# A two-layer attention and mixture network on 8 cores: plain fp32 column tiles in layer 0, gate columns first in the mixtures, reordered loads, dummy matmuls, and a split last group

## The diff under test

- Layer-0 self-attention: transposed probabilities are copied once, in fp32, by ScalarE (every third unit) or VectorE, and not split; the value products are plain fp32 matmuls, each into a strip of 32 output rows. Scores are issued one unit ahead.
- Layer-0 cross-attention: keys and values of the context come from plain fp32 products whose two halves go to the two halves of the output rows; the key products move into the end of self-attention. Scores are plain fp32 matmuls of 64 columns that give queries by keys directly; the products of values and output weights are plain fp32 in two 64-row halves, so those weights (`x0_o`) are no longer split. The zero-padded tiles and their clears go. The last group is computed in two token halves.
- Mixtures: expert and gate columns form a product of their own, ahead of the base columns; small weights are split in the stage before (`mixture_parts`); routing goes tile by tile with one comparison fewer.
- Loads: one constant tile in place of five, the first weight chunk issued ahead of it, and six raw weight buffers in place of four.
- Layer-1 cross-attention: the third key tile takes two passes in place of three; the clears by GpSimd go; the splits of the last weights are ordered otherwise.
- Dummy matmuls (`spin`) are put before and between steps of the boundaries and at the start.

```diff
...
+def spin(k, bank, n):
+
+    for _ in range(n):
+        k.nc.tensor.matmul(bank[:].rearrange("p (a n) -> p a n", n=P), k.uniform[:],
+                           k.uniform[:].unsqueeze(1).to_broadcast([P, KT, P]), start=True, stop=True)
...
-    CHUNKS, RAW, SPLIT = 4, 4, 4
+    CHUNKS, RAW, SPLIT = 4, 6, 4
...
+    def load_first(self, sp):
+        sp.dma_start(self.raw[:, 0, 0:1], self.batches[0][1][:, 0:1]).then_inc(self.first, 16)
...
-        for dst, src in ((cols[:, 0:NCH], a["a0_bq"]), (cols[:, NCH:NCH + 1], a["a0_bkv"]),
-                         (cols[:, NCH + 1:], a["stack"]), (k.ident[:], a["identity"]), (caus_f[:], a["causal4"])):
-            sp.dma_start(dst, src).then_inc(m.cst, 16)
+        w.load_first(sp)
+        sp.dma_start(k.first[:], a["first"]).then_inc(m.cst, 16)
...
+    def by_act(u):
+
+        return u % 3 == 0
+
+    def copied(pe, u):
+
+        on_act = sum(by_act(i) for i in range(u + 1))
+        if on_act:
+            pe.wait_ge(m.out_act, on_act)
+        if u + 1 - on_act:
+            pe.wait_ge(m.out_dve, u + 1 - on_act)
...
-                for bank, rows, cols_ in strip_parts(qt, c):
-                    last = nc.scalar.activation(oh[rows, c, cols_], bank, ACT.Copy)
-                last.then_inc(m.o_hi, 1)
-        w.split_high(act, "x0_q1", 3)
...
+            if 5 <= u < UB + 5 and not by_act(u - 5):
+                i = u - 5
+                dve.wait_ge(m.t_ready, i + 1)
+                if i >= 2:
+                    dve.wait_ge(m.o_ready, i - 1)
+                nc.vector.tensor_copy(pt[:, i % 2], TB[i % 2][:].rearrange("p (n q) -> p n q", q=P)).then_inc(
+                    m.out_dve, 1)
...
-                last = products(nc, out, [(vdh[:, kt, odd], vdl[:, kt, odd], pth[:, u % 2, kt::kts],
-                                           ptl[:, u % 2, kt::kts])], start=v in (0, 2) and kt == 0,
-                                stop=v in (1, UN - 1) and kt == kts - 1, cover=True)
+                for i in range(n):
+                    odd, strip = divmod(j + i, STRIPS)
+                    last = nc.tensor.matmul(OB[qt][strip * STRIP:(strip + 1) * STRIP, 0:P], vd[:, kt, odd],
+                                            pt[:, u % 2, i * kts + kt], start=odd == 0 and kt == 0,
+                                            stop=odd == 1 and kt == kts - 1, skip_group_check=True)
...
+            if u < 4:
+                spin(k, TB[1], 2)
+            if u + 1 < UB:
+                scores(u + 1)
...
+            if u in (UB - 4, UB - 2):
+                pe.wait_ge(m.st_out, 2 * NCH)
+                context_keys(pe, (u - UB + 4) // 2)
...
+        names = [f"x0_{'kv'[which]}{i}" for i in range(HALVES)]
+        if kts[0] == 0:
+            pe.wait_ge(k.cst_in, k.CST)
+            for name in names:
+                w.wait_raw(pe, name)
+        for kt in kts:
+            for i, name in enumerate(names):
+                last = nc.tensor.matmul(bank[half_rows(i), :], k.craw[:, kt], w.raw_chunk(name, kt), start=kt == 0,
+                                        stop=kt == KT - 1)
+        if kts[-1] == KT - 1:
+            last.then_inc(ready, 1)
+
...
+    def scores(pe, u):
+        pe.wait_ge(m.qt_out, PAIRS * (u + 1))
+        if u == 0:
+            pe.wait_ge(m.kt_out, 1)
+            pe.wait_ge(m.vt_out, 1)
+        else:
+            pe.wait_ge(m.scaled, u)
+        for h in range(PER):
+            for t in range(NT):
+                at = (t * PER + h) * CTX
+                last = nc.tensor.matmul(SB[:, at:at + CTX], qT[:, h, t * P:(t + 1) * P],
+                                        kT[:, u % QUARTER, u // QUARTER], start=True, stop=True)
+        last.then_inc(m.s_ready, 1)
+
+    def values(pe, u):
+        w.wait_raw(pe, f"x0_o{u}")
+        for i in range(PAIRS):
+            for j in range(2):
+                last = nc.tensor.matmul(UB[i][half_rows(j), :], vT[:, u % QUARTER, u // QUARTER],
+                                        w.raw_chunk(f"x0_o{u}", 2 * i + j), start=True, stop=True)
+            last.then_inc(m.u_ready, 1)
...
+            if u < LAST:
+                query(pe, u + 1, 0)
+                scores(pe, u)
+            else:
+                project(pe, u - 2, 0)
+                for t in range(NT):
+                    last_score(pe, t)
+                project(pe, u - 2, 1)
             if u:
                 probabilities(pe, u - 1)
-            if u + 1 < X0_GROUPS:
-                query(pe, u + 1, 0)
-
-            pe.wait_ge(m.qt_lo, PAIRS * (u + 1))
-            if u == 0:
-                pe.wait_ge(m.kt_lo, 1)
-            else:
-                pe.wait_ge(m.t_lo, u)
-            for i in range(PAIRS):
-                last = products(nc, TB[:, i * S:(i + 1) * S], [
-                    (kph[:, u, at:at + P], kpl[:, u, at:at + P], qth[:, 2 * i + j], qtl[:, 2 * i + j])
-                    for j, at in ((0, CTX), (1, 0))])
-            last.then_inc(m.st_ready, 1)
-            if u + 1 < X0_GROUPS:
+            values(pe, u)
+            if u < LAST:
                 query(pe, u + 1, 1)
-            pe.wait_ge(m.st_out, u + 1)
-            for t in range(NT):
-                for i in range(PAIRS):
-                    last = nc.tensor.transpose(SB[:, (t * PAIRS + i) * P:(t * PAIRS + i + 1) * P],
-                                               sT[:, i, t * P:(t + 1) * P], k.ident[:])
-            last.then_inc(m.s_ready, 1)
-            if u:
-                project(pe, u - 1)
-
-            w.wait(pe, f"x0_o{u}")
-            if u == 0:
-                pe.wait_ge(m.vt_lo, 1)
-            for i in range(PAIRS):
-                terms = []
-                for j, at in ((0, CTX), (1, 0)):
-                    wh, wl = w.parts(f"x0_o{u}", 2 * i + j)
-                    terms.append((vph[:, u, at:at + P], vpl[:, u, at:at + P], wh, wl))
-                products(nc, UB[i][:], terms).then_inc(m.u_ready, 1)
-        probabilities(pe, X0_GROUPS - 1)
-        project(pe, X0_GROUPS - 1)
+            if 0 < u < LAST - 1:
+                for t in range(NT):
+                    project(pe, u - 1, t)
+        for t in range(NT):
+            project(pe, LAST - 1, t)
+            last_probabilities(pe, t)
+        for t in range(NT):
+            project(pe, LAST, t)
...
     def ahead(u):
 
-        last = X0_GROUPS - 1
-        if u + 2 <= last:
-            return [f"x0_q{u + 2}", f"x0_o{u + 1}"]
-        return [f"x0_o{last}", "f0_w"] if u == last - 1 else ["a1_k", "a1_v"]
+        if u + 2 < LAST:
+            return [f"x0_q{u + 2}"]
+        return [f"x0_q{u + 2}", "f0_w"] if u + 2 == LAST else ["a1_k"]
...
-        for t in (kph, kpl, vph, vpl):
-            last = nc.gpsimd.memset(f32(t[:]), 0.0)
-        last.then_inc(m.zeroed, 1)
...
+    def high(act, i):
+        raw, rounded, _ = splits[i]
+        act.wait_ge(loaded, 64)
+        nc.scalar.activation(rounded[:], raw[:], ACT.Copy).then_inc(m.w_hi, 1)
+
+    def low(pool, i):
+        raw, rounded, rest = splits[i]
+        pool.wait_ge(m.w_hi, i + 1)
+        nc.gpsimd.tensor_tensor(rest[:], raw[:], f32(rounded[:]), ALU.subtract).then_inc(m.w_lo, 1)
...
+    def top_two(dve, t):
+
+        LINKS = 6
+        at = t * LINKS
+        dve.wait_ge(m.exp_done, t + 1)
+        own = e[:, t].unsqueeze(2).to_broadcast([P, NE, NE])
+        other = e[:, t].unsqueeze(1).to_broadcast([P, NE, NE])
+        nc.vector.tensor_tensor(diff[:, t], other, own, ALU.subtract).then_inc(m.link, 1)
+        dve.wait_ge(m.link, at + 1)
+        nc.vector.tensor_tensor(more[:, t], diff[:, t], floor[:], ALU.is_gt).then_inc(m.link, 1)
+        dve.wait_ge(m.link, at + 2)
+        nc.vector.tensor_reduce(over[:, t], more[:, t], AX.X, ALU.add).then_inc(m.link, 1)
+        dve.wait_ge(m.link, at + 3)
+        nc.vector.scalar_tensor_tensor(rank[:, t], over[:, t], 1.5, e[:, t], ALU.is_lt, ALU.mult).then_inc(m.link, 1)
+        dve.wait_ge(m.link, at + 4)
+        nc.vector.tensor_reduce(total[:, t:t + 1], rank[:, t], AX.X, ALU.add).then_inc(m.link, 1)
+        dve.wait_ge(m.link, at + 5)
+        nc.vector.reciprocal(inv[:, t:t + 1], total[:, t:t + 1]).then_inc(m.link, 1)
+        dve.wait_ge(m.link, at + LINKS)
...
+        spin(k, spare, 9 if thresholded else 3)
+        norm.transpose(pe, 0)
+        spin(k, spare, 3 if thresholded else 2)
+        pe.wait_ge(small.made, 2)
+        head(0).then_inc(m.head_ready, 1)
+        if tiles > 1:
+            norm.transpose(pe, 1)
+        w.wait(pe, weights)
+        base(0)
+        if tiles > 1:
+            head(1).then_inc(m.head_ready, 1)
+            raise_weighted(0)
+            base(1)
+            up(0)
...
-        nc.gpsimd.memset(f32(pth[:, :, 2]), 0.0)
-        nc.gpsimd.memset(f32(ptl[:, :, 2]), 0.0)
-        nc.gpsimd.memset(f32(vh[:, 2]), 0.0)
-        nc.gpsimd.memset(f32(vl[:, 2]), 0.0).then_inc(m.zeroed, 1)
...
+            w.split_low(pool, ahead(p)[0], ahead(p)[1] - 1)
...
```

(106 more changed lines are left out.)

739 lines of the change are left out of this document (378 added, 361 removed).

## What the kernel has to compute

```python
# layer 0 (self-attention with head size 16 and one k/v head; causal)
weights = softmax(where(causal, q @ k1.T / sqrt(16), -inf))
attn = (weights @ v1) @ wo_w.T + wo_b
# layer 0 (cross-attention: 32 heads of 128, 8 k/v groups, 64 context rows per core; RMS-normed q and k)
probs = softmax(rmsnorm(h @ Wq.T) @ rmsnorm(c @ Wk.T).T * scale + mask)
y = (probs @ (c @ Wv.T)) @ Wo.T
# layer 0 mixture: top 2 of 8 experts, rank 16
probs = softmax(x @ W_gate.T); top_p, top_i = top_k(probs, 2); top_p /= sum(top_p)
y = x @ W_base.T + b_base + ((x @ A) * route(top_p, top_i)) @ B
# layer 1: self-attention and cross-attention (32 heads of 128, 4 k/v groups), and a mixture with
w = max(softmax(x @ W_gate.T) - 0.125 * sigmoid(x @ W_thr + b_thr), 0); w /= sum(w)
y = x @ W_base.T + b_base + 2 * ((x @ A) * w) @ B
# after each of the six: x = layernorm(x + y)
```

## Where the time went without the edit

| | |
|---|---|
| time, median of 3 runs | 567.57 us (566.86 to 567.9) |
| profiled execution, slowest core (core 5), span | 582.5 us |
| spans of the cores in it | 559.7 to 582.5 us |
| busy: TensorE | 509.5 us (87%) |
| busy: VectorE, ScalarE, GpSimd | 331.2, 325.6, 349.7 us |
| chain that ended last | TensorE 53%, GpSimd 17%, VectorE 13%, ScalarE 8%, issue 7% |
| HBM read, over the span | 66.80 MB, 115 GB/s |

### Its profile

One profiled execution on the slowest core, in us unless ns is written; L12 is line 12 of the kernel. 1 busy time (PEld: TensorE's weight loads), 2 busy tenths in 40 slices (PEclk: granted clock), 3 DMA queues, 4 the chain that ended last, 5 costly groups with the idle time before them and its releaser, 6 DMA issues.

```text
span 582.5 us, 8615 instructions; the slowest of 8 cores (559.7 to 582.5 us)
## 1 busy us (share of the span) xinstructions
PE 509.5 (87%) x2950; PEld 437.0 (75%) x2950; DVE 331.2 (57%) x677; ACT 325.6 (56%) x876; POOL 349.7 (60%) x304
## 2 busy tenths in 40 slices
PE   3778797979999997658998999999779999999964
PEld 3667672657788886545997899998658999999953
DVE  2478756476888886574347555546653344343433
ACT  2789852465666666231385766666702465555630
POOL 2387637167777778564078768777920265555762
PEclk9999999899999999776999899999998888888875
DMA  7941206342444444421006243244420354444000
GB/s 209 282 138 72 74 1 216 129 160 78 146 145 147 140 143 145 145 68 59 20 1 217 75 145 127 92 145 144 144 74 1 98 192 145 145 151 170 42 1 19
DMA packets 12828, 67.62 MB, mean 116 GB/s; under 512 B 2672, under 2 KB 3184, under 8 KB 5232
## 3 DMA queue, kind: packets, MB, share of 16 engines
q1 hardware_dynamic: 12784, 67.06, 34.3%
HBM read 66.80 MB, written 0.26 MB: 115 GB/s over the span
## 4 chain that ended last, share of the span: by engine, by line
PE 53%; POOL 17%; DVE 13%; ACT 8%; issue 7%; DMA 1%; SPq 1%; POOLq 0%; ACTq 0%; DVEq 0%
PE bank L54 35%; POOL w_low L164 12%; PE bank L1771 6%; ACT w_high L150 2%; PE bank L1793 2%; POOL x_rq L1020 2%; ACT a_pb L455 2%; DVE acc L218 2%; POOL x_pb L1036 1%; DVE a_ol L1449 1%; DMA w_raw<-in_a_wq 1%; PE bank L264 1%; PE bank L258 1%; PE bank L239 1%; ACT a_oh L477 1%
## 5 line engine op out<-in xcount | busy, mean ns | idle before, releaser
L164 POOL TENSOR_TENSOR w_low<-w_raw,w_high 128x512 fp32r<-128x512 f32 x177 | 231.6, 1332 | 41.7 <-ACT w_high L150 41.7
L150 ACT ACTIVATE w_high<-w_raw 128x512 fp32r<-128x512 f32 x184 | 105.2, 630 | 3.9 <-DMA w_raw<-in_a_wq 3.9
L54 PE MATMUL bank<-xT_high,w_high 128*128 128x256 f32 (+1 forms) x176 | 51.6, 293 | 2.9 <-DVE w_low L167 2.7
L1321 POOL TENSOR_TENSOR a_pb<-a_pb,a_rinv 128x512 f32<-128x512 f32 (+1 forms) x32 | 25.8, 827 | 44.4 <-DVE a_rinv L1436 44.3
L54 PE MATMUL bank<-xT_low,w_high 128*128 128x256 f32 (+1 forms) x176 | 51.2, 291 | 0.0
L54 PE MATMUL bank<-xT_high,w_low 128*128 128x256 f32 (+1 forms) x176 | 51.1, 291 | 0.0
L1625 POOL TENSOR_TENSOR x_pb<-x_pb,x_rinv 128x640 f32<-128x640 f32 x16 | 20.1, 1254 | 47.0 <-DVE x_rinv L1734 47.0
L1374 ACT ACTIVATE a_pb<-bank,a_nmax 128x256 f32<-128x256 f32 x64 | 26.3, 416 | 25.5 <-DVE a_nmax L1428 24.3
L54 PEld LDWEIGHTS bank<-xT_high,w_high 128*128 128x128 f32 x176 | 34.7, 197 | 3.7 <-DVE w_low L167 3.0
L1771 PE MATMUL bank<-x_xT,w_raw 128*128 128x128 f32 x256 | 36.7, 307 | 0.0
L387 POOL TENSOR_TENSOR a_pb<-a_pb,a_rinv 128x512 f32<-128x512 f32 x24 | 25.0, 1041 | 19.2 <-DVE a_rinv L515 19.0
(11 more groups left out here) (306 smaller groups left out, 1540.2 us busy)
## 6 DMA issues: line engine op xcount, KB each, us to landing
w_raw<-in_x_wq SPq DMA_DIRECT2D x16, 1024.0 KB, 5.6
w_raw<-in_x_wo SPq DMA_DIRECT2D x16, 1024.0 KB, 4.9
w_raw<-in_a_wo SPq DMA_DIRECT2D x9, 1024.0 KB, 4.8
w_raw<-in_a_wq SPq DMA_DIRECT2D x8, 1024.0 KB, 4.9
w_raw<-in_x_wk SPq DMA_DIRECT2D x3, 1024.0 KB, 5.0
w_raw<-in_x_wv SPq DMA_DIRECT2D x3, 1024.0 KB, 4.8
w_raw<-in_f_w SPq DMA_DIRECT2D x2, 1024.0 KB, 4.8
w_raw<-in_a_wk SPq DMA_DIRECT2D x1, 1024.0 KB, 6.4
```

The source lines that it names most:

```text
L54: last = nc.tensor.matmul(out, lhsT, rhs, start=start and i == 0, stop=stop and i == len(passes) - 1, skip_group_check=cover)
L150: self.nc.scalar.activation(self.high[:, slot, c], raw, ACT.Copy).then_inc(self.m.high_act, 1)
L164: self.nc.gpsimd.tensor_tensor(self.low[:, slot, c], raw, f32(self.high[:, slot, c]), ALU.subtract).then_inc(self.m.low_pool, 1)
L1321: last = nc.gpsimd.tensor_tensor(pv, pv, rinv[:, p % 2, :, q:q + 1].to_broadcast([P, 2, S - q * P]), ALU.mult)
```

## Expected

The prediction took TensorE to bound the layer-0 cross-attention groups. Its savings summed as 11 + 16 + 6 + 7 + 7 + 5 + 6 = 58 us, so 567.6 - 58 = about 510 us, range 496 to 527.

## Measured

New time over old: 0.9074, so faster.

The changed kernel takes 515.09 us (median of 4 runs) against 567.22 us: a ratio of 0.9074, with a 95% interval from 0.9025 to 0.9124. The forecast was 510 us, from 496 to 527.

The account below looks back on a forecast made before the run.

Parts of the forecast that it names:

- TensorE bounds the groups: Layer-0 cross-attention groups: TensorE sets the pace, busy 104.79 of 116 us at full clock, 14.5 us a group.
- Four plain fp32 matmuls cost at most 1.75 us: Layer-0 cross-attention groups: four matmuls for values and output weights replace twelve passes of 2.8 us, at most 1.75 us.
- 11 us from the groups: Layer-0 cross-attention groups: cheaper value products and scores save 1.5 us a group, some 11 us in all.
- half a microsecond: Layer-0 cross-attention groups: padded scores and their return transposes were to shrink by about this much.
- 6 us from the last group in halves: Layer-0 cross-attention: computing the last group in halves saves perhaps 6 us.
- 16 us from the boundary: Boundary into layer-0 cross-attention: low parts, normalisation beside clears, key products moved ahead and paired value products give 16 us.
- 7 us from self-attention: Layer-0 self-attention: one copy in place of a split, and whole-tile outputs, take 7 us off the stage.
- 5 us from the layer-0 mixture: Layer-0 mixture: early gate columns, earlier splits and a held clock, as in the last mixture, take 5 us.
- 7 us from the last mixture: Last mixture, 33 us at clock 0.67: early gate columns, earlier splits and a held clock take 7 us.
- A pass fewer in layer-1 cross-attention: Layer-1 cross-attention: saves part of 6 us, a sum shared with starts, clears and clock at the other boundaries.
- The way to the other side, a lower clock from more activity: Groups and layer 1: plain fp32 matmuls and dummies bring a lower clock, ending near 575 us; slower 0.02.

## Afterwards

### Why the prediction held, and where its steps missed

The main cause of the 52 us is layer-0 cross-attention, which fell from 152.2 to 120.6 us. It has two parts of like size: TensorE's shorter groups with a smooth start (14.7 us), and the boundary ahead of them, in which no low parts and no clears stand in GpSimd's queue ahead of what the others wait for (12.1 us). Two runs price what lies in them: with the values' matmuls all on one half of the output rows the stage takes 12.05 us more, and with four clears of GpSimd put back 6.0 us more. The rest of the stage's gain was read from the traces and not tried alone. The last group gave 4.9 us. The other stages gave 19 us together. That the forecast came within 5 us of 515.09 us is in part luck: it had too much for the boundary (4 us), the layer-0 mixture (3 us) and layer-1 cross-attention (which lost 3 us), and too little for the groups (4 us) and layer-1 self-attention.

**TensorE bounds the groups: right, and shown.** The change leaves TensorE busy 77.76 of 79.21 us there. With the values' matmuls all on one half of the output rows, TensorE needs 1.76 us more a group and the stage grows by 12.05 us (ratio 0.9298 against 0.9074).

**Four plain fp32 matmuls cost at most 1.75 us: 1.87 us, close by luck, with a wrong reading.** The prediction took eight records of 3.65 us for eight matmuls. They were four: a plain fp32 matmul of 512 columns leaves two records, 0.43 us apart, and costs 0.86 us on one half of the rows. Four of them would be 3.5 us, more than the 2.8 us of the twelve passes they replace. What made them 1.87 us is that two halves of the output rows run at once: records start in pairs 7 ns apart. The Trainium skill, TensorE: Matmul & The Clock Gate, Part 3, The mechanism, says that matmuls on different tiles of the array overlap, with starts about 4 ns apart; the trace agrees, with 7 ns. It also says that matmuls start strictly in program order; with the four issued half by half (two on one half, then two on the other) the records still paired up, 13 ns apart, where records on one half start 0.43 us apart or more, and the third matmul's increment came on the fourth record, so here the measurement decides otherwise.

**11 us from the groups: 14.7 us.** The steady groups went from 14.73 to 13.42 us: 0.9 us from the values and 0.4 us from the query transposes, in whose middle TensorE waited for VectorE (1.30 us, now 0.87 us). The scores gave nothing, where the forecast had half a microsecond: padded scores and return transposes took 1.42 and 0.35 us, the plain fp32 scores take 1.73 us. That is 7.5 us over the last five periods, the last of them shortened, and 1.3 us in the first. The forecast left out the second group of the kernel before, which took 19.3 us and takes 13.4 us now. Its TensorE on core 2 (start us, us, what; in brackets the idle time before and what ended it):

```profile
127.08 0.66 PE L804 MATMUL bank<-ident,x_q 128*128 128x128 f32 x4 [1.12 <-DVE x_ul L867]
129.62 0.84 PE L772 MATMUL bank<-ident,x_pb 128*128 128x128 f32 x4 [1.89 <-POOL x_pb L1036]
...
131.54 0.63 PE L54 MATMUL bank<-w_high,xT_high 128*128 128x512 f32 x1
131.97 0.63 PE L54 MATMUL bank<-w_low,xT_high 128*128 128x512 f32 x1
```

It stood idle for 1.12 and 1.89 us, the second time for the scaled probabilities, and then ran at a granted clock of 0.56 (129.6 to 133.5 us), with passes 0.42 us apart in place of 0.23 us. The two make up the 4.6 us over a steady group. In the changed kernel the probabilities are transposed behind half of the next queries and the scores, not ahead of them, and TensorE waits only ahead of the query transposes there (1.45 us). No run tried this order alone. A period read from the middle of a loop says nothing on its first turns.

**6 us from the last group in halves: 4.9 us, with a cause that the forecast did not name.** In the last group of the kernel before TensorE stood idle for 1.96 and 1.76 us, and behind each the passes ran at the lower clock: 12 score passes 0.21 us apart in place of 0.12 us, and some 13 wide ones 0.43 us apart in place of 0.23 us. From these, an estimate of 3.6 us. The granted clock there was 0.76 (218.14 to 239.3 us); in the changed kernel it is 1.00. What the halves give beyond keeping TensorE busy was not tried alone.

**16 us from the boundary: 12.1 us.** The step that was over-sized is the sum of VectorE's normalisation of 5.5 us, GpSimd's low parts and the two key products, as if each stood on the chain alone. Four clears put back behind the roots cost 6 us in the stage (ratio 0.9193), but through GpSimd's queue, as the root for the keys starts 5.5 us later; the normalisation itself took 1.38 us. So the clears are a real cause; that their two delays did not add up in the kernel before is argued and not shown, as the long normalisation did not come back.

**7 us from self-attention: 7.5 us.** From the first query product to the first statistics it takes 66.2 us in place of 73.7 us, and the context's key products (two blocks of 1.87 us) are now inside it. The start gave 2.2 us more. No run took a part of this stage back, so which part gave the 7.5 us is not shown; the cores differ by up to 3.7 us at its end.

**5 us from the layer-0 mixture: 1.8 us.** Early gate columns do move the routing forward, but the inverse root of the next norm waits until 220.43 us for four low parts of GpSimd, although its input is there at 218.15 us. With these four left to the next stage the mixture is 2.1 us shorter and the next stage 2.6 us longer. The forecast had taken a shorter chain on VectorE for a shorter stage.

**7 us from the last mixture: 5.7 us,** of which about 2.7 us is the clock: without dummies the stretch takes 18.76 us at a granted clock of 0.69, with them 16.01 us at 0.95.

**A pass fewer in layer-1 cross-attention: wrong sign.** The stage grew by 3.0 us. The pass that was left has 64 rows, and matmuls on either side of it wait: starts are 0.21 and 0.31 us apart where full ones follow each other every 0.12 us, and the next one follows in 0.25 in place of 0.15 us, in nearly all of the 16 steps. With the same pass over all 128 rows, half of them zero, the stage takes 110.1 us in place of 115.4 us and the kernel 510.25 us (ratio 0.8988). The 0.30 us a step would be 4.8 us over 16 steps, so the rest of the stage gained about 2 us.

**Layer-1 self-attention: 5.2 us, hardly foreseen.** The forecast did not speak of one line: a copy of two elements a row, moved from VectorE to ScalarE. In the kernel before, core 2:

```profile
311.27 4.99 POOL L164 TENSOR_TENSOR w_low<-w_raw,w_high 128x512 fp32r<-128x512 f32 x4
311.34 4.94 DVE L1449 CAST a_ol<-a_vml 128x2 fp32r<-128x2 f32 x1
316.19 0.68 DVE L1450 TENSOR_TENSOR a_ol<-bank,a_oh 128x510 fp32r<-128x510 f32 x1
```

The copy takes 4.94 us, as long as GpSimd works on from one low part to the next; TensorE then waits 2.13 us for what follows and runs its next passes 0.43 us apart. But on core 7 of the same execution:

```profile
312.49 5.04 POOL L164 TENSOR_TENSOR w_low<-w_raw,w_high 128x512 fp32r<-128x512 f32 x4
...
312.59 1.24 DVE L1449 CAST a_ol<-a_vml 128x2 fp32r<-128x2 f32 x1
```

There the copy ended with the first of the four, and the stage took 161.4 us against 163.5 to 164.6 us on cores 2, 3 and 6. So the long copy is worth 2 to 3 us; what gave the rest of the 5.2 us is open. None of it was tried alone. The Trainium skill, SBUF — State Buffer, Who interferes with whom, says that copies and tensor_scalar of VectorE can take a port pair that GpSimd shares, and that whoever comes first holds it for the whole instruction while the other is fully blocked. The trace agrees that the later one waits, and with one instruction of GpSimd on core 7; elsewhere the wait lasted through four in a row (4.94 us beside 4.99 us, and the normalisation of 5.5 us beside four clears), and there the measurement decides. Pauses of GpSimd are not needed for VectorE to get in: the normalisation took 1.38 us with waits between the clears, and 1.38 us too in the changed kernel at 224.06 us, beside six subtractions that followed each other at once. What decides between one and four is open.

**The way to the other side, a lower clock from more activity, did not come.** The forecast pointed to a clock of 0.67, but that stood where TensorE was busy only 20.84 of 33 us. The granted clock was 0.98 over the changed kernel's span, and without the dummies it is lower (0.946 to 0.971) and the kernel 6 us slower (ratio 0.9177).

### What to carry to other kernels

For these wide products plain fp32 in place of three passes paid because two matmuls went to different halves of the output rows and ran side by side (1.87 us, against 3.58 us on one half and 2.8 us for the passes); count the records of one matmul before pricing it. A matmul over fewer rows than its neighbours can cost more than a full one padded with zeros. Price a boundary by the queue of the engine that holds the small steps (here GpSimd's roots), and look for tiny VectorE copies beside long GpSimd work. After each wait of TensorE of a microsecond or two, look at the spacing of the passes behind it: in the last group of the kernel before, waits of 3.7 us were followed by some 3.6 us (an estimate) of lower clock.

### What the runs showed that was not expected

- Matmuls on different halves of the output rows start side by side also when two of the same half stand ahead of them in the program (pairs 13 ns apart, against 7 ns when alternating).
- A 64-row matmul among 128-row ones of 256 to 320 columns starts 0.21 us after the one before it, the next one 0.31 us after it, and the one behind that after 0.25 us, where 0.12, 0.12 and 0.15 us are usual; a step is 0.40 us longer.
- A VectorE copy of 128x2 elements took 4.94 us beside GpSimd's chain of four subtractions on core 2 and 1.24 us beside the same chain on core 7; its median over 16 is 0.66 us.
- Dummy matmuls of 512 columns held the granted clock of the last mixture at 0.95 in place of 0.69, worth 2.7 us in a stretch of 16 us.
